# The fourth run of edges' node one-hot on ScalarE, and sums of threes and turns of rows issued before the record matmuls

## What was changed

Run 3, 96 nodes wide (32 to 128), moves from VectorE's list to ScalarE's. `ACT_NODES`, the length of ScalarE's part of the one-hot and of its scratch `distance`, thereby goes from 576 to 864 floats a partition. In TensorE's step, `sum_threes(g + AHEAD)`, and in step 0 `turn_rows_in(1)`, now stand before the record matmuls instead of behind them.

```diff
-ON_ACT = (0, 1, 2)
-ON_DVE = (3, 4, 5)
+ON_ACT = (0, 1, 2, 3)
+ON_DVE = (4, 5)
...
             def window_step(g, k):
                 p = k % PAIR
                 first = isinstance(g, int) and g == 0
-                if not first:
+                if first:
+                    turn_rows_in(1)
+                else:
                     count_ranks(g + 1, 1 - p)
+                    sum_threes(g + AHEAD, p)
 
                 pe.wait_ge(s["at_rank"], g + 1)
                 pe.wait_ge(s["values"], g + 1)
...
                 i.then_inc(s["rec_mm"], 1)
-                if not first:
-                    sum_threes(g + AHEAD, p)
-                if first:
-                    turn_rows_in(1)
                 if isinstance(g, int) and g + AHEAD + 1 in PART_ENDS[1:]:
```

## The program it belongs to

```python
# layer 0
msgs = x[edge_col] * edge_vals[:, None]
agg0 = jax.ops.segment_sum(msgs, edge_row, num_segments=3125)
x = _layernorm(x + agg0 @ weight)
# layer 1
agg1 = jax.ops.segment_sum(edge_attr, edge_dst, num_segments=3125)
h = jnp.concatenate([x, agg1, u_exp], axis=1)
h = _layer_norm(jax.nn.relu(h @ W1 + b1), g1, be1)
h = _layer_norm(jax.nn.relu(h @ W2 + b2), g2, be2)
x = _layernorm(x + (h @ W3 + b3))
```

## Where the time went without the edit

| what | value |
|---|---|
| time, median of 3 runs | 467.88 us (467.58 to 469.16) |
| time of the profiled execution | 469.12 us, span 467.4 us |
| busy share PE, DVE, ACT, POOL | 87%, 83%, 61%, 10% |
| granted TensorE clock, mean over the span | 0.956 |
| TensorE's idle time before L1050 (released by DVE L801) | 27.5 us |
| ScalarE's idle time before L555, the first copy after the aggregation (released by PE L1068) | 39.1 us |
| share of the ending chain: DVE L801, L792, L787 | 7%, 5%, 3% |
| share of the ending chain: PE L1050, L1021 | 6%, 3% |

### One profiled run, no edit

The page is one execution under the profiler, slowest core; times in us unless marked ns, Lnnn a source line. Parts: engine busy times, 40 slices in busy tenths (PEclk is TensorE's granted clock), DMA queues, the critical chain, the costliest instruction groups (busy, mean ns, idle before and its releaser), DMA issues.

```text
span 467.4 us, 14613 instructions
## 1 busy us (share of the span) xinstructions
PE 405.8 (87%) x5423; PEld 359.9 (77%) x5423; DVE 389.8 (83%) x739; ACT 287.4 (61%) x854; POOL 45.9 (10%) x75
## 2 busy tenths in 40 slices
PE   0569878996978886999999999999999999999943
PEld 0336665664666655999999999999999999999932
DVE  2688989999889999999889888888989888987133
ACT  1355745876557762466677766767777766677721
POOL 5452000000000004950000000000000000000000
PEclk9998988999889998999999999999999999999965
DMA  5463689979456600000000000000000000000000
GB/s 126 139 205 114 200 209 299 267 209 310 114 196 206 204 0 3 1 1 1 2 7 12 7 7 7 7 7 7 7 11 8 7 7 7 7 7 7 8 12 16
DMA packets 31288, 34.74 MB, mean 74 GB/s; under 512 B 4566, under 2 KB 31232, under 8 KB 31232
## 3 DMA queue, kind: packets, MB, share of 16 engines
q1 hardware_dynamic: 28000, 33.63, 23.8%
q10 hardware_dynamic: 2400, 0.06, 0.3%
q0 software_dynamic: 832, 0.24, 0.3%
HBM read 32.33 MB, written 1.60 MB: 73 GB/s over the span
## 4 chain that ended last, share of the span: by engine, by line
PE 67%; DVE 25%; issue 4%; DMA 2%; ACT 1%; DVEq 0%; ACTq 0%
PE bank L1133 31%; PE bank L1123 16%; DVE arena L801 7%; PE bank L1050 6%; DVE arena L792 5%; DVE rank_all L787 3%; PE bank L1177 3%; PE bank L1021 3%; PE bank L1142 2%; DMA first_w<-in_edge_weight 2%; PE bank L1154 1%; PE bank L1175 1%; PE bank L1174 1%; PE bank L1172 1%; DVE in_set L753 1%
## 5 line engine op out<-in xcount | busy, mean ns | idle before, releaser
L1133 PE MATMUL bank<-arena,x_sb 125*128 125x125 f32 x1250 | 160.4, 279 | 0.0
L1133 PEld LDWEIGHTS bank<-arena,x_sb 125*128 125x128 f32 x1250 | 147.2, 192 | 2.7
L587 ACT ACTIVATE arena<-bank 125x500 f32<-125x500 f32 (+1 forms) x175 | 94.4, 546 | 69.0 <-PE bank L1123 37.1
L843 DVE TENSOR_TENSOR arena<-arena,records 128x3328 f16<-128x3328 f16 x50 | 95.3, 1908 | 0.0
L1123 PE MATMUL bank<-arena 128*128 128x125 f16 x1300 | 85.1, 220 | 3.6 <-DVE arena L843 3.6
L1123 PEld LDWEIGHTS bank<-arena 128*128 128x128 f16 x1300 | 79.6, 99 | 4.3 <-issue 3.7
L1068 PE MATMUL bank<-arena 128*32 128x128 f32 x1800 | 58.5, 287 | 0.0
L522 ACT ACTIVATE arena<-number,lo_now 128x32 f32<-128x32 f32 (+2 forms) x225 | 56.5, 334 | 0.8
L1068 PEld LDWEIGHTS bank<-arena 128*32 128x32 f32 x1800 | 51.0, 116 | 7.7 <-issue 6.9
L1050 PE MATMUL bank<-arena 128*128 128x104 f16 x450 | 28.7, 225 | 27.5 <-DVE arena L801 27.5
L838 DVE TENSOR_TENSOR arena<-records,node_no 128x3328 f16<-128x3328 f16 x25 | 48.4, 1936 | 3.9 <-issue 3.3
(11 more groups left out here) (145 smaller groups left out, 492.6 us busy)
## 6 DMA issues: line engine op xcount, KB each, us to landing
arena<-in_edge_attr SPq DMA_DIRECT2D x25, 1152.0 KB, 6.0
x_sb<-in_x SPq DMA_DIRECT2D x5, 312.5 KB
out<-result SPq DMA_DIRECT2D x25, 62.5 KB
src_rows<-in_src SPq DMA_DIRECT2D x24, 9.0 KB
w_rows<-in_edge_weight POOLq DMA_DIRECT2D x20, 9.0 KB, 3.2
dst_rows<-in_dst SPq DMA_DIRECT2D x18, 9.0 KB
dst_all<-in_dst SPq DMA_DIRECT2D x1, 207.5 KB
w_sb<-in_L_gnn_W SPq DMA_DIRECT2D x2, 64.0 KB
```

The lines of the kernel that those rows point to most:

```text
L587: nc.scalar.activation(adj[k][:, 0:n], adj_ps[k][0:W, 0:n], ACT.Copy).then_inc(s["adj"], 1)
L843: TT(by_pairs(weighted[p][k]), by_pairs(src1h), from_records(b, 2 + k), ALU.mult).then_inc(s["weighted"], 1)
L1133: i = MM(agg0_ps[p][:, 0:W], x_sb[:, slot, :], adj[ORDER[p][q]][:, c * W:(c + 1) * W], start=(slot == 0), stop=(slot == TILES - 1))
```

## On the chip

New time over old: 0.9668, so faster.

The changed kernel takes 452.30 us (median of 4, 451.92 to 453.04) against 468.52 us for the kernel before in the same comparison. The medians lie 16.2 us apart. The ratio of the fast runs is 0.9668, interval 0.9642 to 0.9694: faster by 3.3%. The forecast was 458.0 us with a range of 453.5 to 463.0.

What follows compares the result with a forecast made beforehand. Up to about 184 us VectorE was taken to set the pace, with ScalarE the steady step's new limit after the change. Terms of 2.7, 2.2, 3 and 2.1 us make 10 off 467.9: 458.0 us, range 453.5 to 463.0.

Steps and rivals of the forecast that it cites:

- The moved comparison takes 0.37 us off VectorE's step: Edge part: VectorE loses the 128x288 comparison, 452 ns in its row, counted as 0.37 us because starts overlap.
- A steady step gains only 0.15 us: Edge part, 18 steady steps: ScalarE's period of about 5.1 us replaces 5.25 us; 2.7 us in all.
- The listed 6.2 us of waits for sums, of which 3 come back: Count scan's waits for sums of threes, mostly 1.25 us at the half clock: 3 of 6.2 us return.
- Six steps with prepare or check work give 2.2 us: Edge part: some six steps preparing or checking rows keep VectorE as the limit, 0.37 us each, 2.2 us.
- The turns ahead give back 2.1 us in step 0: Step 0: VectorE waited 2.20 us for the rows' turns behind 18 record matmuls; 2.1 us returns.
- The node part stays: After 184 us: the node part is bound by TensorE and its time does not change.
- The other side: Edge part: ScalarE's added work costs 1.5 us or more, steady step 5.55 us, about 469.5 us; slower 0.03.

## Afterwards

### Why the prediction was wrong

The direction was right; the gain of 10 us was too small, and 452.3 us lies under the range of 453.5 to 463.0. The main cause of the measured outcome: TensorE's sums of threes stood behind 18 record matmuls, and VectorE's count scan, which needs them, waited for them in every plain step. With the sums ahead, a plain step became VectorE's own work alone, and only then did the comparison that moved to ScalarE shorten it: the order alone gave 10.1 us (457.93 us), the moved comparison alone nothing that can be told from zero (467.84 against 468.03, ratio 0.998 to 1.0009), the two together 16.2 us (452.30).

Point by point:

- **The moved comparison takes 0.37 us off VectorE's step.** Right as a size: the distance from the comparisons to the next operation fell from 0.80 to 0.43 us. But with only that changed, plain steps stayed at 5.25 us, because the scan waited. That VectorE alone set the pace of a plain step was wrong. It had 0.21 us of waiting in it, which no row of a plain step lists up to 137 us; in the seven steps from 138.60 us on the rows list 0.20 to 0.28 us each.
- **A steady step gains only 0.15 us, since ScalarE becomes the limit; its slack is 1.25 us and its new work 1.1.** This is the step of the prediction that failed. Plain steps fell by 0.60 us, from 5.25 to 4.65. ScalarE's work grew as priced: its 12 distances take 3.05 us where 9 took 2.26, and its rectifier 1016 ns where it took 776. Its own cycle is indeed longer than the step, 4.86 to 5.17 us in the loop against VectorE's 4.76 to 4.87. But it runs ahead of the consumer, by 2.87 us in window 18 and still 1.84 us in window 24. With the added distances left out after the first window the plain steps were the same, 4.65 and 4.76 us, and so was the time, 452.45 us: ScalarE set no plain step.
- **The listed 6.2 us of waits for sums, of which 3 come back, since TensorE is itself slow at the half clock.** Misread and mis-sized. The 6.2 us are twelve waits between 46 and 186 us; only two of them are of 1.25 us, two more, of 0.99 and 0.74, lie in slowed steps, and seven are the short ones of the loop's plain steps. A fifth slowed step, with 1.25 us, came before 46 us. The five slowed steps gave 8.16 us; without five times the plain 0.60 that leaves 5.2 us by which they had waited longer than a plain step, where the prediction took 3. With the order alone changed, a step at a mean granted clock of 0.54 took 5.03 us, like its neighbours: VectorE's scan no longer waited for TensorE's slow matmuls in it.
- **Six steps with prepare or check work give 2.2 us.** Right in kind: there are four besides the first, and they gave 1.91 us, 0.37 and 0.38 for those with check work, where the scan had listed no wait and only the comparison counted.
- **The turns ahead give back 2.1 us in step 0.** VectorE's wait of 2.20 us for the turns fell to 0.46, and the distance between the first two rank one-hots by 1.80, but the kernel with the turns put back behind the record matmuls took 452.65 us, 0.35 more and within the spread of its runs. In the profiled executions step 2 evened it out, 6.50 us in the changed kernel and 4.66 with the turns behind, by TensorE's clock. With the transfers of x moved behind those of the edge features the same edit was worth 1.1 us. A step that starts early can also run into a feature transfer: one landed at 75.2 us, and the aggregation began at 75.47. The term was right for the wait and too large for the end; how much of it the clock took and how much the transfers stays open.
- **The node part stays.** Right: 290.55 us and 290.84.
- **The other side, ScalarE costing more than its slack.** It did not come. Its sum is a little off as well: 24 steps at 0.3 are 7.2 us up, 5.1 come off for the sums and the turns, and that makes 470.0 us, not 469.5.

Fewer half-clock stretches are not the main cause: in the edge part the mean granted clock was 0.95 before and 0.96 after, with the order alone changed it was again 0.95 for a gain of 10.1 us, and the kernel that loads x last had 0.94 and was the fastest of all. The page "Perfetto Trace Analysis" of the Trainium skill (section "Optimizing Scalar/DVE Operations") says that where VectorE is saturated, moving work to ScalarE may make sense. Here VectorE was busy 20.35 of 21 us between 84 and 105 us, and the move alone gave a ratio of 0.9994: its busy share was no proof that it was the limit. The same section says of the fixed data-access overhead of an instruction that its profiled duration is about twice the time for which it keeps the engine busy, since the half that is the write acknowledgement overlaps with the next instruction. That agrees with the `own_count` operation, displayed at 0.64 us, whose successor could start 0.56 us after it; this overlap of 0.08 us covered part of the 0.21 us wait.

### What to carry to other kernels

Before a step is called bound by an engine without listed waits, compare the distance between its instructions' starts with the same pair in a step where the other engine was surely early; here 0.77 us in a step before against 0.56 in one after gave the wait away. Look at short waits of one kind in all steps too: seven listed ones of 0.20 to 0.28 us pointed at the same cause. Price two edits that meet at one wait together, since together they can be worth more (16.2 us here) than one by one (0.2 and 10.1). An engine that runs ahead through buffers does not limit a stretch until its lead is used up, so compare its lead with the loss per step before calling it the new limit: here the lead fell by 1.03 us over six steps and 1.84 us were left. A total near zero does not show that an edit does nothing: a later wait or a stretch at the lower clock can take the gain back, so compare step by step.

### What the hardware showed that I had not expected

- Half-clock stretches need not cost time. With TensorE's order alone changed, a step at a mean granted clock of 0.54 took 5.03 us; before, steps with slow record matmuls (up to 1.74 us instead of 1.00) took up to 6.83 instead of 5.25 to 5.43. But they can: in the changed kernel, with the clock at 0.62 between 31 and 40 us, the step from the third to the fourth rank one-hot took 6.50 us instead of 4.65. It did so in that execution; the same step took 5.13 us with x late, and 4.65 without ScalarE's added distances, at the full clock.
- A wait for data could cost twice. Without ScalarE's added distances TensorE stood 2.10 us for a feature transfer, and the 72 aggregation matmuls behind it took 3.80 us at the lower clock instead of 2.17.
- TensorE stopped inside a run of 72 aggregation matmuls, for 0.78 and 0.49 us with "issue" as the cause, at 82 and 88 us, while the DMA engines were busy 0.89 of the time (84 to 94 us). With x late, at a DMA share of 0.81 in that stretch, these stops were gone. That they were late instruction fetches is a guess that no run here tests.
